# Maximum scores through four one-bank PSUM slots, in smaller pieces spread evenly

### What is the reference?

```python
xn = _layernorm(x, axis=-1)
# attention on xn, b=2, s=1024, H=16, HD=16
scores = jnp.einsum('bqhd,bkhd->bhqk', q, k) * scale
bias = alibi_slopes[:, None, None] * rel
causal = pos[None, :] <= pos[:, None]
scores = jnp.where(causal[None, None], scores + bias[None], NEG)
attn = jax.nn.softmax(scores, axis=-1)
out = jnp.einsum('bhqk,bkhd->bqhd', attn, v).reshape(b, s, d)
out = out @ out_w.T + out_b
...
x = x + _L0_attn_ref(xn, ...) + _L0_ffn_ref(xn, ...)
```

### What was edited?

`max_pieces` cuts a piece at 512 columns, so that query tiles 4 to 7 come as two pieces a head, the first of 512 columns; every piece fits one bank, and the two slots of two banks become four of one bank. The first part of a cut tile is reduced into `mx_lo`, and one VectorE maximum of 128x16 elements combines the two at the end of the group. The places of the pieces in `ORDER` come from one formula that spreads them by cost from 0.16 of a group's time before its predecessor's exponentials to 0.78 of them. `EARLY`, the number of pieces placed two groups ahead, follows from the formula.

```diff
@@ -48,9 +48,10 @@
 
 def max_pieces():
 
-    out = [(0, 0, 4), (1, 0, 2), (1, 2, 2)]
+    out = [(0, 0, 4, 0, P), (1, 0, 2, 0, 2 * P), (1, 2, 2, 0, 2 * P)]
     for qt in range(2, QT):
-        out += [(qt, j, 1) for j in range(HG)]
+        w = (qt + 1) * P
+        out += [(qt, j, 1, c, min(w, c + CH)) for j in range(HG) for c in range(0, w, CH)]
     return out
 
 
@@ -58,21 +59,22 @@
 NP = len(PIECES) + 1
 NBUF = 4
 RING = 6
-EARLY = 3
+MAX_FROM, MAX_TO = -0.16, 0.78
+
+
+def piece_times():
+
+    cost = [(c1 - c0) * nj + 100 for _, _, nj, c0, c1 in PIECES]
+    return [MAX_FROM + (MAX_TO - MAX_FROM) * sum(cost[:p]) / sum(cost) for p in range(NP)]
+
+
+EARLY = sum(x < 0 for x in piece_times())
 
 
 def schedule():
-
-
-
     items = [("exp", s, j) for s in range(NS) for j in range(HG)]
     exp_cost = [CH - max(0, STEPS[s][1] * P - STEPS[s][0] * CH) + 230 for _, s, _ in items]
-
-    pieces = []
-    for (ahead, ps), (start, end) in WINDOWS:
-        cost = [(1 + PIECES[p][0]) * P * PIECES[p][2] + 200 if p < NP - 1 else 100 for p in ps]
-        pieces += [(start + (end - start) * sum(cost[:n]) / sum(cost), ahead, p) for n, p in enumerate(ps)]
-    pieces.sort()
+    pieces = sorted((x % 1.0, 2 if x < 0 else 1, p) for p, x in enumerate(piece_times()))
     out, now = [], 0
     for item, cost in zip(items, exp_cost):
         out.append(item)
@@ -85,9 +87,6 @@
 
 
 
-FIRST_HALF = 11
-WINDOWS = [((1, range(EARLY, FIRST_HALF)), (0.0, 0.18)), ((1, range(FIRST_HALF, NP)), (0.2, 0.8)),
-           ((2, range(EARLY)), (0.84, 0.98))]
 OUT_AFTER = 3
 COPY_AT = (K_TOP * TT // 2, K_TOP * TT // 2 + 8)
 ORDER = schedule()
@@ -166,6 +165,7 @@
         v_sb = sb("v_sb", [P, NG, QT, HG * HD])
         yg = sb("yg", [P, 4, D])
         mx = sb("mx", [P, 2, HG * QT])
+        mx_lo = sb("mx_lo", [P, 2, HG, QT // 2])
         nr = sb("nr", [HG * QT, 2, 3, P], BF16)
         nrf = sb("nrf", [HG * QT, 2, P])
         slot_i = sb("slot_i", [P, K_TOP, TT], I32)
@@ -333,6 +333,7 @@
         s_ff = sem("first_max_scores_read")
         s_mxr = sem("max_scores_ready")
         s_mxf = sem("max_slot_freed")
+        s_mxc = sem("max_halves_combined")
         s_nstep = sem("neg_step")
         s_n = sem("neg_ready")
         s_nl = [sem(f"neg_loaded{p}") for p in range(2)]
@@ -378,7 +379,7 @@
         HI_OF = [sum(j[0] in ("w", "x", "qk") for j in JOBS[:n + 1]) for n in range(NJ)]
 
         OUT_BANK = 3
-        EXP_CREDIT, PV_CREDIT, MX_CREDIT = 3, 2, 2
+        EXP_CREDIT, PV_CREDIT, MX_CREDIT = 3, 2, 4
         DMA = 16
         N_CONST = 10
         E_LATE = -(-(RING * 3 * CH * 2 + 2 * CH * 4) // (KC * 2 * F * 4))
@@ -993,7 +994,7 @@
 
                 ready, freed, n = (s_fr, s_ff, HG * QT) if first else (s_mxr, s_mxf, g * NP - 1)
                 dve.wait_ge(ready, n + 1)
-                src = bank(6, P, HG * QT)
+                src = bank(6 if first else 4 + n % 4, P, HG * QT)
                 v.tensor_scalar(nr[:, par, 0, :], src, -1.0, None, ALU.mult).then_inc(s_nstep, 1)
                 dve.wait_ge(s_nstep, g * 2 + 1)
                 v.scalar_tensor_tensor(nrf[:, par, :], src, -1.0, nr[:, par, 0, :], ALU.mult,
@@ -1047,13 +1048,19 @@
             def maxima(g, par, p):
 
                 n = (g - 1) * NP + p
-                qt, j0, nj = PIECES[p]
-                w = (qt + 1) * P
+                qt, j0, nj, c0, c1 = PIECES[p]
+                w = c1 - c0
                 dve.wait_ge(s_mxr, n + 1)
-                src = ps[:, (4 + 2 * (p % 2)) * CH:(4 + 2 * (p % 2)) * CH + nj * w].rearrange("p (j w) -> p j w", j=nj)
-                dst = mx[:, par, :].rearrange("p (j t) -> p j t", j=HG)[:, j0:j0 + nj, qt]
-                last = v.reduce_max(dst, src, axis=AX.X)
-                last.then_inc(s_mxf, 1)
+                src = bank(4 + n % 4, nj * w).rearrange("p (j w) -> p j w", j=nj)
+                if c1 == (qt + 1) * P:
+                    dst = mx[:, par, :].rearrange("p (j t) -> p j t", j=HG)[:, j0:j0 + nj, qt]
+                else:
+                    dst = mx_lo[:, par, j0:j0 + nj, qt - QT // 2]
+                v.reduce_max(dst, src, axis=AX.X).then_inc(s_mxf, 1)
+                if p == NP - 2:
+                    high_t = mx[:, par, :].rearrange("p (j t) -> p j t", j=HG)[:, :, QT // 2:]
+                    dve.wait_ge(s_mxf, MX_CREDIT + n + 1)
+                    v.tensor_tensor(high_t, high_t, mx_lo[:, par, :, :], ALU.max).then_inc(s_mxc, 1)
 
             def beside(g, par, ahead):
                 for dg, p in [x[1:] for x in ORDER if x[0] == "max"]:
@@ -1287,20 +1294,20 @@
 
             def max_scores(g, par, p):
                 pe.wait_ge(s_mxf, (g - 1) * NP + p + 1)
-                base = (4 + 2 * (p % 2)) * CH
+                out = bank(4 + ((g - 1) * NP + p) % 4)
                 if p == NP - 1:
                     pe.wait_ge(s_mxf, MX_CREDIT + g * NP - 1)
-                    te.transpose(bank(6, P, HG * QT), mx[:, par, :], ident[:, :]).then_inc(s_mxr, 1)
+                    pe.wait_ge(s_mxc, g)
+                    te.transpose(out[0:HG * QT, 0:P], mx[:, par, :], ident[:, :]).then_inc(s_mxr, 1)
                     return
-                qt, j0, nj = PIECES[p]
-                w = (qt + 1) * P
+                qt, j0, nj, c0, c1 = PIECES[p]
+                w, diag = c1 - c0, c1 == (qt + 1) * P
                 for j in range(j0, j0 + nj):
-                    at = base + (j - j0) * w
-                    q = q_buf[g % NBUF][0:K_MAX, j, qt * P:(qt + 1) * P]
-                    for c in range(0, w, CH):
-                        e = min(w, c + CH)
-                        te.matmul(ps[:, at + c:at + e], q, k_buf[g % NBUF][0:K_MAX, j, c:e], start=True, stop=e < w)
-                    ins = te.matmul(ps[:, at + w - P:at + w], idb, mask_q, start=False, stop=True)
+                    at = (j - j0) * w
+                    ins = te.matmul(out[:, at:at + w], q_buf[g % NBUF][0:K_MAX, j, qt * P:(qt + 1) * P],
+                                    k_buf[g % NBUF][0:K_MAX, j, c0:c1], start=True, stop=not diag)
+                    if diag:
+                        ins = te.matmul(out[:, at + w - P:at + w], idb, mask_q, start=False, stop=True)
                 ins.then_inc(s_mxr, 1)
 
             def exp_scores(g, s, par, heads):
```

### What does the profiler show before the change?

The page is one execution under the profiler, slowest core; times in us unless marked ns, Lnnn a source line. Parts: engine busy times, 40 slices in busy tenths (PEclk is TensorE's granted clock), DMA queues, the critical chain, the costliest instruction groups (busy, mean ns, idle before and its releaser), DMA issues.

```text
span 496.7 us, 8349 instructions
## 1 busy us (share of the span) xinstructions
PE 435.9 (88%) x2973; PEld 256.1 (52%) x2973; DVE 324.2 (65%) x602; ACT 248.6 (50%) x567; POOL 181.3 (37%) x200
## 2 busy tenths in 40 slices
PE   3588963489699999998999999999999999999896
PEld 3447842267477667774444344444444444434444
DVE  2869761184457566678875867758687676872366
ACT  1632240130233334334766767667676676766650
POOL 2290677412700000001888887876110100920000
PEclk9799995599999999999999999999999999999999
DMA  8887994168989995434218339173160300002122
GB/s 260 171 355 270 368 326 169 63 214 258 199 181 240 221 247 155 128 96 137 62 46 158 74 73 160 45 130 45 35 114 2 78 18 3 1 2 50 39 69 84
DMA packets 50489, 66.41 MB, mean 134 GB/s; under 512 B 12433, under 2 KB 43285, under 8 KB 48883
## 3 DMA queue, kind: packets, MB, share of 16 engines
q1 hardware_dynamic: 45667, 55.18, 42.1%
q0 software_dynamic: 3680, 10.31, 8.3%
q10 hardware_dynamic: 1104, 0.41, 0.3%
HBM read 39.30 MB, written 27.25 MB: 134 GB/s over the span
## 4 chain that ended last, share of the span: by engine, by line
PE 63%; DVE 15%; DMA 7%; ACT 5%; another core or an unknown queue 5%; issue 4%; SPq 1%; DVEq 0%; ACTq 0%
PE ps L1330 14%; PE ps L1314 11%; PE ps L1302 11%; PE ps L1225 7%; DVE mx L1055 6%; DMA x_in<-sorted_tokens 5%; PE ps L1241 4%; PE ps L1317 3%; PE ps L1303 2%; PE ps L1352 2%; PE ps L1216 2%; DMA x_sb<-x 2%; PE ps L1172 2%; ACT pt L778 2%
## 5 line engine op out<-in xcount | busy, mean ns | idle before, releaser
L778 ACT ACTIVATE pt<-ps 128x512 f32<-128x512 f32 (+3 forms) x384 | 166.7, 492 | 75.3 <-PE ps L1317 48.5
L1055 DVE TENSOR_REDUCE mx<-ps 128x1 f32<-128x384 f32 (+6 forms) x189 | 153.8, 863 | 48.7 <-PE ps L1303 47.3
L1330 PE MATMUL ps<-pt,vg 128*32 128x512 f32 (+3 forms) x768 | 71.9, 492 | 0.0
L619 POOL DMA_INDIRECT yg<-sorted_outputs,slot_i x32 | 32.3, 1011 | 104.4 <-DMA sorted_outputs<-y_out 96.0
L1314 PE MATMUL ps<-qk 111*128 111x512 bf16 (+3 forms) x192 | 54.6, 328 | 3.1 <-ACT pt L778 1.6
L1314 PE MATMUL ps<-qs,ks 111*128 111x512 bf16 (+3 forms) x192 | 55.1, 327 | 0.8
L1225 PE MATMUL ps<-w_gu,hx 128*128 x192 | 52.1, 395 | 3.3 <-issue 1.6
L1302 PE MATMUL ps<-qk 108*128 108x512 bf16 (+3 forms) x192 | 50.2, 328 | 2.7 <-DVE mx L1055 2.2
L1317 PE MATMUL ps<-cbf 128*128 128x128 bf16 x256 | 52.2, 220 | 0.0
L1303 PE MATMUL ps<-cbf 128*128 128x128 bf16 x224 | 46.4, 220 | 0.0
L751 ACT ACTIVATE hx<-ps 128x384 f32<-128x384 f32 (+1 forms) x48 | 22.9, 478 | 40.0 <-PE ps L1216 38.3
(11 more groups left out here) (177 smaller groups left out, 695.1 us busy)
## 6 DMA issues: line engine op xcount, KB each, us to landing
sorted_tokens<-y_out SPq DMA_DIRECT2D x12, 512.0 KB, 5.0
qk_parts<-parts SPq DMA_DIRECT2D x16, 384.0 KB
x_in<-sorted_tokens SPq DMA_DIRECT2D x48, 128.0 KB, 4.9
sorted_outputs<-y_out SPq DMA_DIRECT2D x48, 128.0 KB, 3.0
qk<-qk_parts SPq DMA_DIRECT2D x8, 384.0 KB
w_gu<-e_gu SPq DMA_DIRECT2D x1, 2816.0 KB
x_sb<-x SPq DMA_DIRECT2D x4, 512.0 KB, 9.4
w_dn<-e_dn SPq DMA_DIRECT2D x1, 2048.0 KB
```

Of the source, the lines that this page charges most:

```text
L619: g_.indirect_dma_start(out=yg[:, n % 4, :], out_offset=None, in_=ysd, in_offset=bass.IndirectOffsetOnAxis(ap=slot_i[:, k, t:t + 1], axis= ...
L778: sc.activation(pt[:, s % 4, j, lo:CH], bank(n % 3)[:, lo:CH], ACT.Exp).then_inc(s_exp, 1)
L1055: last = v.reduce_max(dst, src, axis=AX.X)
L1330: ins = te.matmul(ps[32 * j:32 * j + 32, OUT_BANK * CH + lo:(OUT_BANK + 1) * CH], vg[:, par, kb, j, :], pt[:, s % 4, j, lo:CH], start=kb = ...
```

### What were the times without the change?

| what | measured |
|---|---|
| time, median of three runs | 478.92 us (474.28, 478.92, 480.23) |
| profiled execution: span (a time of its own is not listed for it) | 496.7 us |
| busy share of TensorE / VectorE / ScalarE | 88% / 65% / 50% |
| chain that ended last, by engine | TensorE 63%, VectorE 15%, DMA 7%, ScalarE 5% |
| VectorE maxima (L1055), 189 reductions | 153.8 us busy |
| stretch 350 to 385 us: TensorE, VectorE, ScalarE busy | 34.37, 25.60, 24.09 us |
| granted TensorE clock in that stretch | 1.00 |

### What did the forecast say?

TensorE and VectorE, alternating, were each put near a 26 us floor, with 28.8 us a group expected; seven groups with maxima at 2.5 us each give about 17 us less: 462 us, 452 to 474 us in 8 of 10 cases.

### Faster or slower?

Run time went down by 3.4%.

| | before | after |
|---|---|---|
| time, median of 6 runs | 478.88 us (474.28 to 482.17) | 462.32 us (458.9 to 464.96) |
| ratio | | 0.9656, 95% interval 0.9603 to 0.971 |
| span of the profiled execution (its own time) | 496.7 us | 459.7 us (461.5 us) |
| first maximum score to last output, in that execution | 265.0 us | 249.2 us |
| group of four heads, mean of six | 31.5 us | 29.0 us |

The account below looks back on a forecast made before the run.

Parts of the forecast that it names:

- TensorE and VectorE wait for each other: Attention stage: the two engines wait in turn; VectorE's maxima hold 17.3% of the chain, some 5.4 us of a 31.3 us group.
- TensorE alone leaves 25.9 us of a group: Attention group: TensorE's share of the chain leaves about 25.9 us, beside about 26 us that VectorE then needs.
- bursts which four short slots don't bridge: Attention group: bursts of weighted sums not wholly bridged by four short slots, so 28.8 us a group is expected, not 26.
- The allowance: Attention group: 28.8 us expected instead of 26, for unbridged bursts and both engines being close to the same floor.
- VectorE's price: VectorE reductions: 16 more a group cost 2.6 us, the combining maximum perhaps 0.3 us; 2.9 us of added reductions.
- the feared outcome: Attention: short second parts empty the ring during bursts and VectorE becomes the limit; worst case about 490 us, slower by over 2% with 0.05.
- more pieces ahead of the first exponentials cost 1 us: Ahead of the first exponentials: more pieces cost perhaps 1 us, work that is taken out of the groups that follow.
- the 160 ns that the prediction took from durations: VectorE reductions: from 512 to 1024 columns each grows by 527 ns, so about 160 ns of each are fixed.

### Why the prediction came out right, and which step of it failed

The time fell by 16.6 us because four slots and an even spread let TensorE run on while VectorE reduces: its waits for VectorE to free score slots went from 6.0 to 2.1 us a group, and a group of four heads from 31.5 to 29.0 us. Six such groups in a row became 14.8 us shorter, and the stretch ahead of them 0.9 us. What was forecast, 462 us, is what was measured (462.32 us), with 28.8 us forecast for a group. But one step was wrong, another had the wrong cause and a price was too large. They did not show in the sum, and that it came out within 0.3 us is luck.

**That TensorE and VectorE wait for each other, and that four slots with an even spread take this away: right.** The kernel was taken apart on the chip:

| slots in use for maximum scores | places | group | TensorE waits for VectorE, a group | time |
|---|---|---|---|---|
| two of two banks, whole pieces | old | 31.5 us | 6.0 us | 478.9 us |
| two of two banks, whole pieces | even | 30.5 us | 4.5 us | 475.0 us |
| four of one bank, cut pieces | old | 30.2 us | 3.2 us | 469.4 us |
| four of one bank, cut pieces | even | 29.0 us | 2.1 us | 462.3 us |
| two of one bank, cut pieces | even | 34.4 us | 11.6 us | 498.3 us |

The waits are those of the profile over four groups, divided by four. By their ratios to the kernel before, the slots alone take off 1.7% (interval 0.9 to 2.5), the places alone 1.0% (0.6 to 1.5), both together 3.4% (2.9 to 4.0); the part that neither has alone, some 0.7%, is within what the intervals leave open. The last row separates number of slots from size of pieces: cut pieces through two slots are slower than whole pieces through two. What the even places do with four slots is not all VectorE's: with the old places VectorE's maxima are in the chain of none of its six groups, and a group still takes 30.2 us. There TensorE's weight loads for the transposed scores wait 3.3 us for ScalarE in four groups, against 0.9 us with the even places; no run tests whether that is the reason.

**That TensorE alone leaves 25.9 us of a group, about as much as VectorE's 26 us: wrong.** TensorE alone needs about 29 us. With 5.8 us of VectorE's work a group taken out (the first part of each cut tile read 64 columns instead of 512), TensorE's waits for VectorE fell from 2.1 to under 0.2 us a group, and a group stayed at 28.96 us, against 29.03 us. With 24 of a group's 64 small mask matmuls taken out and VectorE's work left, it fell to 27.97 us and the kernel to 454.3 us. The number of 25.9 us came from the chain, by taking off the share of VectorE, and failed twice. The stretch that was read, 400 to 440 us, was no whole number of groups and held the longest VectorE piece, 2.83 us, both at its start and near its end; over exactly one group the share is 13.1%, not 17.3%, which leaves 27.3 us. And a piece that the chain puts down to VectorE is not time in which TensorE stood still. In the timeline of TensorE before, inside the one piece at 401.67 us:

```profile
401.90 0.49 PE L1302 MATMUL ps<-qk 108*128 108x512 bf16 x2
402.23 0.22 PE L1303 MATMUL ps<-cbf 128*128 128x128 bf16 x1
402.29 0.38 PE L1314 MATMUL ps<-qs,ks 111*128 111x512 bf16 x1
402.68 0.55 PE L1302 MATMUL ps<-qk 108*128 108x512 bf16 x2
403.07 0.22 PE L1303 MATMUL ps<-cbf 128*128 128x128 bf16 x1
403.13 0.60 PE L1314 MATMUL ps<-qs,ks 111*128 111x512 bf16 x2
```

Matmuls of both kinds of scores (L1302 for the maxima, L1314 for the exponentials) run through it; only the gaps between them were to be had. The floor could have been read from spacing, which is the same before and after (before, a 512-column matmul at 232.58 us and the next one at 232.80 us). In the timeline of TensorE after, in a stretch without waits:

```profile
224.63 0.38 PE L1307 MATMUL ps<-ks,qs 108*128 108x512 bf16 x1
224.85 0.38 PE L1321 MATMUL ps<-qs,ks 111*128 111x512 bf16 x1
225.07 0.33 PE L1307 MATMUL ps<-ks,qs 108*128 108x384 bf16 x1
225.24 0.22 PE L1310 MATMUL ps<-cbf 128*128 128x128 bf16 x1
225.29 0.38 PE L1321 MATMUL ps<-qs,ks 111*128 111x512 bf16 x1
```

A 512-column matmul starts 0.22 us after the one before it, though its row is 0.38 us long; a 128-column mask holds 0.05 to 0.06 us. A group has 36,864 score columns (72 times 512 in all, 15.8 us) and 64 masks (3.5 us), and the weighted sums are 29.5% of a group's chain after (8.6 us): 28 us, near the 29.0 us measured; where the last 1 us goes is open. The Trainium skill, page "VectorE: DVE Perf Modes", section "The TRN2 errata", gives a matmul max(60, 6 + columns) cycles at 2.4 GHz, which makes an estimate of 216 ns for 512 columns and 56 ns for 128; the trace agrees with both.

**That bursts which four short slots don't bridge would leave 28.8 us instead of 26: the size was near, the cause was not.** The 2.8 us were no remaining alternation. In five of the six groups after, VectorE has no part in the chain; in the sixth it has 19%, and that group is only 0.2 us longer. The allowance happened to stand where TensorE's missing time was, which is luck.

**That VectorE's price is 2.9 us a group: too large, and it did not matter.** VectorE's busy time rose by 1.0 us a group, from 92.86 to 96.96 us in four groups, and stayed 5 us below TensorE's. For the same reason the feared outcome, VectorE as the limit at about 490 us, did not come. (Its own sum, 7 times 2.9 us on top of 479 us, makes 499 us.) It has a real counterpart, though: the same cut pieces with two of the four slots in use took 498.3 us.

**That more pieces ahead of the first exponentials cost 1 us, which is taken out of later work: right.** Eight pieces instead of three now stand ahead of the first matmul whose scores go to the exponentials. It starts at 231.67 us before and at 211.69 us after:

```profile
231.67 0.39 PE L1314 MATMUL ps<-qs,ks 111*128 111x512 bf16 x1
```

```profile
211.69 0.38 PE L1321 MATMUL ps<-qs,ks 111*128 111x512 bf16 x1
```

From the first maximum score (229.62 and 208.32 us) that is 2.05 us before and 3.37 us after, 1.3 us more. The rest of the stretch, up to the first small VectorE operation that negates this group's maxima, is 2.2 us shorter, so that the whole stretch gains 0.9 us where each later group gains about 2.5 us.

### What carries over to other kernels?

When two engines alternate over a few buffers, first find out how long each would take alone, over a whole number of periods and from the distances between starts where nothing waits; the slower one is all that deeper buffering can reach (here 29 us of 31.5), and after that only less work on it counts. An engine's share of the chain is not time to be won: VectorE's 13.1% of a group before, 4.1 us, went away and the group became 2.5 us shorter; the one group after in which it has 19% is about 0.2 us longer than the others. Smaller pieces pay only if more of them are in flight: the same cut pieces, evenly spread, made the kernel 3.4% faster through four slots and 3.8% slower through two. Even placing in the instruction order was worth about 1% by itself, and takes no memory.

### What was not expected of the hardware?

A VectorE reduction from PSUM overlaps the next one, so that its row is longer than what it costs. In the timeline of VectorE after, in a stretch without waits:

```profile
215.05 0.68 DVE L1059 TENSOR_REDUCE mx_lo<-ps 128x1 f32<-128x512 f32 x1
215.64 0.28 DVE L1059 TENSOR_REDUCE mx<-ps 128x1 f32<-128x128 f32 x1
215.84 0.68 DVE L1059 TENSOR_REDUCE mx_lo<-ps 128x1 f32<-128x512 f32 x1
216.44 0.28 DVE L1059 TENSOR_REDUCE mx<-ps 128x1 f32<-128x128 f32 x1
```

A reduction of 512 columns holds VectorE for 0.60 us and one of 128 for 0.20 us, about 80 ns less than the rows say. So the fixed part of a further reduction is some 70 ns (0.20 us less a third of the 0.40 us that 384 columns more take), not the 160 ns that the prediction took from durations, and 16 of them cost about 1.1 us a group. The Trainium skill, page "VectorE: DVE Perf Modes", section "The TRN2 errata", gives 120 cycles plus one an element at 0.96 GHz for a VectorE operation from PSUM to SBUF, which makes an estimate of 258 and 658 ns: near the durations of 280 and 680 ns of the rows here. The distance between starts is what counts in a full queue.

TensorE's busy share hid the loss: before, it was busy 122.79 of 125.30 us over four groups, 98%, and yet 2.5 us of each group could be taken away, because the rows of pipelined matmuls, 0.38 us for 0.22 us of progress, cover the gaps. The busy time of before, 320.5 to 445.8 us (stretch and its length, PE, PEld, DVE, ACT, POOL, granted clock, DMA share, GB/s):

```profile
320.50:445.80 125.30, 122.79 (x1031) 56.28 (x1030) 92.86 (x126) 88.71 (x200) 40.73 (x39) 1.00 0.24 44
```

TensorE's 122.79 us and VectorE's 92.86 us stand in it.
